# Four graph layers on one core: layer 2's two log maps of neighbouring blocks as one on 128x8, layer 3's last small chain on VectorE, and layer 3's row work 24 units apart

**Trace summary.** One profiled execution on the slowest core, in us unless ns is written; L12 is line 12 of the kernel. 1 busy time (PEld: TensorE's weight loads), 2 busy tenths in 40 slices (PEclk: granted clock), 3 DMA queues, 4 the chain that ended last, 5 costly groups with the idle time before them and its releaser, 6 DMA issues.

```text
span 1472.6 us, 22624 instructions
## 1 busy us (share of the span) xinstructions
PE 1283.5 (87%) x8198; PEld 1090.2 (74%) x8198; DVE 1167.8 (79%) x1993; ACT 1063.2 (72%) x1932; POOL 398.2 (27%) x887
## 2 busy tenths in 40 slices
PE   5377998999947998998899899999999989999990
PEld 3256776888847988888888888777788767777780
DVE  3879996688779999999999567777777766777772
ACT  3457777677758998998899557766666766777662
POOL 0011002000000101101110103666555542665546
PEclk9779998999977999999999999999999999999995
DMA  9999875889964444444444536555656455567620
GB/s 326 395 383 371 347 276 204 313 314 354 351 266 172 172 172 145 151 171 165 172 172 172 228 124 257 234 225 223 259 224 229 172 229 229 229 246 300 236 62 14
DMA packets 80719, 341.84 MB, mean 232 GB/s; under 512 B 3680, under 2 KB 13024, under 8 KB 73440
## 3 DMA queue, kind: packets, MB, share of 16 engines
q1 hardware_dynamic: 67216, 315.11, 56.4%
q10 hardware_dynamic: 13392, 25.30, 4.5%
HBM read 313.13 MB, written 27.26 MB: 231 GB/s over the span
## 4 chain that ended last, share of the span: by engine, by line
PE 36%; DVE 32%; POOL 17%; DMA 6%; issue 4%; SPq 3%; ACT 2%; POOLq 0%; ACTq 0%
POOL ps L1390 8%; PE TP L623 6%; PE TP L535 6%; DVE ring L1277 5%; DVE ring L1267 5%; DVE R L1273 4%; DMA ring<-in_adj_dram 4%; PE OT L557 4%; PE OT L559 4%; PE OT L558 4%; PE OT L646 3%; PE OT L647 3%; PE OT L648 3%; DVE e_beside L1277 3%; DVE e_beside L1267 2%
## 5 line engine op out<-in xcount | busy, mean ns | idle before, releaser
L684 PE MATMUL OT<-H,ET 128*128 128x128 f32 x2048 | 284.8, 283 | 41.0 <-ACT ET L943 39.7
L684 PEld LDWEIGHTS OT<-H,ET 128*128 128x128 f32 x2048 | 250.8, 193 | 65.8 <-ACT ET L943 62.0
L832 ACT ACTIVATE hi<-TP 128x512 fp32r<-128x512 f32 x256 | 152.4, 597 | 126.8 <-PE TP L535 126.1
L1115 DVE TENSOR_TENSOR lo<-TP,hi 128x512 fp32r<-128x512 f32 x256 | 175.1, 687 | 67.5 <-ACT hi L832 65.8
L1068 DVE TENSOR_TENSOR lo<-TP,hi 128x512 fp32r<-128x512 f32 x256 | 172.7, 687 | 66.9 <-ACT hi L762 64.2
L762 ACT ACTIVATE hi<-TP 128x512 fp32r<-128x512 f32 x256 | 151.7, 597 | 95.2 <-PE TP L623 84.9
L535 PE MATMUL TP<-idf,ring 128*128 128x128 f32 x1280 | 191.8, 272 | 0.0
L535 PEld LDWEIGHTS TP<-idf,ring 128*128 128x128 f32 x1280 | 159.5, 140 | 41.9 <-issue 0.2
L623 PE MATMUL TP<-idf,ring 128*128 128x128 f32 x1024 | 159.5, 280 | 21.1 <-DMA ring<-in_adj_dram 21.0
L623 PEld LDWEIGHTS TP<-idf,ring 128*128 128x128 f32 x1024 | 132.4, 145 | 59.6 <-DMA ring<-in_adj_dram 16.6
L943 ACT ACTIVATE ET<-TP 128x512 f32<-128x512 f32 x256 | 143.2, 629 | 12.5 <-PE TP L669 12.4
(11 more groups left out here) (197 smaller groups left out, 3016.5 us busy)
## 6 DMA issues: line engine op xcount, KB each, us to landing
ring<-in_adj_dram SPq DMA_DIRECT2D x120, 2048.0 KB, 8.9
ring<-at_scratch SPq DMA_DIRECT2D x24, 2048.0 KB, 7.9
at_scratch<-ring ACTq DMA_DIRECT2D x24, 1024.0 KB, 10.8
ring<-in_adj_dram SPq DMA_DIRECT2D x4, 1024.0 KB, 7.6
H<-in_L_gnn_inlayer_dram SPq DMA_DIRECT2D x2, 1024.0 KB, 8.2
e_beside<-in_L_gnn_inlayer_dram SPq DMA_DIRECT2D x2, 1024.0 KB, 13.4
out_dram<-X SPq DMA_DIRECT2D x8, 256.0 KB, 7.0
W<-in_L_gnn_W_dram ACTq DMA_DIRECT2D x1, 128.0 KB, 4.1
```

What stands on the lines that cost most here:

```text
L684: mm = pe.matmul(OT[i // R4][:, r * P:(r + 1) * P], ET[:, g % BUFS, k, :], H[:, g * R4 + k, :], start=(g == 0 and k == 0), stop=(g == GROU ...
L832: act.activation(HI[n % DEEP].rearrange("p (r m) -> p r m", r=R4), src, ACT.Copy)\
L1115: dve.tensor_tensor(LO[n % DEEP].rearrange("p (r m) -> p r m", r=R4), src, HI[n % DEEP].bitcast(F32).rearrange("p (r m) -> p r m", r=R4), ...
```

**Old kernel.**

| what | value |
|---|---|
| time, median of 3 runs | 1473.35 us |
| profiled execution: its own time, and its span | 1474.38 us, 1472.6 us |
| busy over the span: TensorE, VectorE, ScalarE, GpSimd | 87%, 79%, 72%, 27% |
| TensorE busy of the 40 us from 940 (layer 2) | 37.17 us |
| TensorE busy of the 40 us from 1300 (layer 3) | 37.79 us |
| TensorE busy of the 40 us from 1380 (layer 3) | 40.00 us |
| last block: last product ends | 1434.7 us |
| last block: ScalarE starts to copy its sums (L837), behind squares of the block before | 1435.91 us |
| last block: ScalarE's squares of `pq` end (L841) | 1440.9 us |

**Task.**

```python
def _norm(v):          return jnp.maximum(jnp.linalg.norm(v, axis=-1, keepdims=True), EPS)
def log_map_zero(y):   n = _norm(y); return jnp.arctanh(jnp.clip(n, 0.0, MAX_TANH)) * y / n
def exp_map_zero(v):   n = _norm(v); return jnp.tanh(n) * v / n
def h_add(x, y):
    xy, x2, y2 = ...   # row sums of x*y, x*x, y*y
    num = (1.0 + 2.0 * xy + y2) * x + (1.0 - x2) * y
    den = 1.0 + 2.0 * xy + x2 * y2
    return num / jnp.maximum(den, EPS)
def h_mul(x, W):       return exp_map_zero(log_map_zero(x) @ W)

x = x + _L2_gnn_ref(h, adj, L2_gnn_weight)
h = jnp.maximum(_layernorm(x, axis=-1), 0.0)
# layer 3
g = h_add(h_mul(h, embed), embed_bias)
neigh = exp_map_zero(adj @ log_map_zero(g))
out = h_add(h_mul(jnp.concatenate((h, neigh), axis=1), layer), layer_bias)
x = x + out
```

**Patch.** Layer 2: the first log map of block 0 is done ahead; for blocks 0 to 6 the second log map waits for the squares of the next block's `h` and is done with that block's first one, on 128x8 (`sq13` to `sc01`); `late2`, which uses it, moves from offset 53 to 62, for all but the last block. Layer 3: the row work of neighbouring blocks is at least 24 units apart instead of 28 (in layer 3 `BASE` was 319, 347, 375, 403, 431, 459, 487, 515 and is 319, 343, 367, 391, 416, 448, 480, 512). The last block's chain is issued on VectorE, with three square roots left on GpSimd. The first of these stands inside block 6's mix, and the other two behind it. Block 6's final sum (`mobius`) moves from offset 38 to 46, which is behind `last_map` and ahead of the last block's `W3`.

```diff
-        BASE[_g] = max(BASE[_g], BASE[_g - 1] + 28)
+        BASE[_g] = max(BASE[_g], BASE[_g - 1] + 24)
...
-TURN_H, EMBED_H, LOGS2, TAKE_PQ2, DOT2, TANH2, MOBIUS2, LOGS2B, LATE2 = 20, 23, 24, 26, 28, 33, 38, 49, 53
+TURN_H, EMBED_H, LOGS2, TAKE_PQ2, DOT2, TANH2, MOBIUS2, LATE2 = 20, 23, 24, 26, 28, 33, 38, 62
+LAST_LOGS2, LAST_LATE2 = 49, 53
 TAKE_PQ3, TANH3, LOGS3, W3, TANH3B, MOBIUS3 = 9, 14, 18, 23, 33, 38
+LAST_MAP, LAST_MIX, MOBIUS3_BEFORE = 12, 30, 46
...
+            def settled(n, ins):
+                ins.then_inc(last_step, 1)
+                dve.wait_ge(last_step, n)
+
+            def last_map():
+                root0, root1, nth, th, nrc, g, n2, t, q, far, inv = (last[:, i, :] for i in (0, 1, 2, 4, 6, 9, 10, 11, 12, 13, 14))
+                dve.wait_ge(root_done, 1)
+                dve.tensor_scalar(nth, root0, H_EPS, None, ALU.max).then_inc(last_nth, 1)
+                dve.wait_ge(last_nth, 1)
+                settled(1, dve.reciprocal(g, nth))
+                dve.wait_ge(last_th, 1)
+                settled(2, dve.tensor_tensor(g, g, th, ALU.mult))
+                settled(3, dve.tensor_tensor(n2, g, g, ALU.mult))
+                settled(4, dve.tensor_tensor(n2, n2, sq1[:, :], ALU.mult))
+                dve.tensor_tensor(n2, n2, cols_of(nh2, BLOCKS - 1), ALU.add).then_inc(last_n2, 1)
+                dve.wait_ge(root_done, 2)
+                dve.tensor_scalar(nrc, root1, H_EPS, MAX_TANH, ALU.max, ALU.min).then_inc(last_nrc, 1)
...
+                dve.wait_ge(last_ln, 1)
+                settled(16, dve.tensor_tensor(t, last[:, 7, :], last[:, 8, :], ALU.subtract))
+                settled(17, dve.tensor_tensor(t, t, inv, ALU.mult))
+                settled(18, dve.tensor_tensor(sc0[:, :], t, q, ALU.add))
+                dve.tensor_tensor(sc1[:, :], sc0[:, :], g, ALU.mult).then_inc(coef_ready, 1)
+
+            def last_mix():
+                root, nth, th, g, xy, x2, a, d = (last[:, i, :] for i in (15, 3, 5, 9, 10, 11, 12, 13))
+                dve.wait_ge(root_done, 3)
+                dve.tensor_scalar(nth, root, H_EPS, None, ALU.max).then_inc(last_nth, 1)
...
+                settled(30, dve.tensor_scalar(x2, x2, -1.0, 1.0, ALU.mult, ALU.add))
+                dve.tensor_tensor(be[:, :], x2, d, ALU.mult).then_inc(mix_ready, 1)
+
             def post3(s, j):
+                if s == BLOCKS - 1 and j == LAST_MAP:
+                    last_map()
+                if s == BLOCKS - 1 and j == LAST_MIX:
+                    last_mix()
...
-                mobius(hv[:, :, :], lB, s, s + (BLOCKS + 1), None, j - MOBIUS3)
-                if j == MOBIUS3 + 3:
+                at = MOBIUS3_BEFORE if s == BLOCKS - 2 else MOBIUS3
+                mobius(hv[:, :, :], lB, s, s + (BLOCKS + 1), None, j - at)
+                if j == at + 3:
...
+            def last_root(k, src, ready, value):
+                pool.wait_ge(ready, value)
+                pool.tensor_tensor(last[:, (0, 1, 15)[k], :], src, half[:, FIRST], ALU.pow).then_inc(root_done, 1)
...
+                if root_last:
+                    last_root(0, sq1[:, :], sq1_ready, 2 * BLOCKS)
+                ch.tt(d, d, mone[:, FIRST], ALU.pow)
...
             def post2(s):
-                pool.wait_ge(sq1_ready, s + 1)
-                ch = Chain(s * PER2)
-                log_map(ch, sc0[:, :], sq1[:, :], s * 2 + 1)
                 mix(ch, sq2[:, :], y2[:, 0:1], sc0[:, :], s + 1, s + 1, s + 1)
                 if s < BLOCKS - 1:
                     root(3, s + 1)
-                pool.wait_ge(sq3_ready, s + 1)
-                log_map(ch, sc1[:, :], sq3[:, :], s * 2 + 2, s_ready, s + 1)
+                    pool.wait_ge(sq1_ready, s + 2)
+                    pool.wait_ge(sq3_ready, s + 1)
+                    log_map(ch, sc01[:, :], sq13[:, :], s + 2, BOTH, s_ready, s + 1)
+                else:
+                    pool.wait_ge(sq3_ready, s + 1)
+                    log_map(ch, sc1[:, :], sq3[:, :], s + 2, SECOND, s_ready, s + 1)
...
-            for s in range(0, BLOCKS):
+            for s in range(0, BLOCKS - 1):
                 post3(s)
+            last_root(1, last[:, 10, :], last_n2, 1)
+            last_root(2, sq2[:, :], sq2_ready, 2 * BLOCKS)
```

More of the change, by code:

```diff
@@ L171, in build @@
         nhalf = sb("nhalf", [P, TILES])
-        half = sb("half", [P, R4])
+        half = sb("half", [P, 2 * R4])
         one = sb("one", [P, R4])
-        mone = sb("mone", [P, R4])
+        mone = sb("mone", [P, 2 * R4])
         deg = sb("deg", [P, TILES])
@@ L190, in build @@
         rcp = sb("rcp", [P, R4])
-        sq1 = sb("sq1", [P, R4])
+        sq13 = sb("sq13", [P, 2 * R4])
+        sq1, sq3 = sq13[:, 0:R4], sq13[:, R4:2 * R4]
         sq2 = sb("sq2", [P, R4])
-        sq3 = sb("sq3", [P, R4])
         dot = sb("dot", [P, R4])
-        ln1 = sb("ln1", [P, R4])
-        ln2 = sb("ln2", [P, R4])
+        ln1 = sb("ln1", [P, 2 * R4])
+        ln2 = sb("ln2", [P, 2 * R4])
         th = sb("th", [P, R4])
-        nrc = sb("nrc", [P, R4])
+        nrc = sb("nrc", [P, 2 * R4])
         nth = sb("nth", [P, R4])
-        sc0 = sb("sc0", [P, R4])
-        sc1 = sb("sc1", [P, R4])
+        sc01 = sb("sc01", [P, 2 * R4])
+        sc0, sc1 = sc01[:, 0:R4], sc01[:, R4:2 * R4]
         al = sb("al", [P, R4])
         be = sb("be", [P, R4])
-        ps = sb("ps", [P, 8, R4])
+        ps = sb("ps", [P, 8, 2 * R4])
+        last = sb("last", [P, 16, R4])
         spare = sb("spare", [P, 3, SPARES])
@@ L315, in build @@
         pool_step = sem("pool_step")
+        root_done = sem("root_done")
+        last_step = sem("last_step")
+        last_n2 = sem("last_n2")
+        last_nth = sem("last_nth")
+        last_th = sem("last_th")
+        last_nrc = sem("last_nrc")
+        last_ln = sem("last_ln")
         bias_scaled = sem("bias_scaled")
@@ L346, in build @@
         SUMS_DMAS, CONST_DMAS = 5, 8
-        PER2 = 52
-        PER3 = 39
+        FIRST, SECOND, BOTH = slice(0, R4), slice(R4, 2 * R4), slice(0, 2 * R4)
         def tiles_of(t, s):
@@ L860, in take_pq, with logs @@
                 act.activation(pq[:, :, :], PQ[:, :, :], ACT.Copy).then_inc(pq_ready, 1)
-            def logs(n):
+            def logs(n, cols):
                 act.wait_ge(nrm_ready, n)
-                act.activation(ln1[:, :], nrc[:, :], ACT.Ln, bias=1.0)
-                act.activation(ln2[:, :], nrc[:, :], ACT.Ln, bias=1.0, scale=-1.0).then_inc(ln_ready, 1)
+                act.activation(ln1[:, cols], nrc[:, cols], ACT.Ln, bias=1.0)
+                act.activation(ln2[:, cols], nrc[:, cols], ACT.Ln, bias=1.0, scale=-1.0).then_inc(ln_ready, 1)
             def tanh(n):
@@ L870, in tanh, with last_tanh, last_logs @@
                 act.activation(th[:, :], nth[:, :], ACT.Tanh).then_inc(th_ready, 1)
-            L2_LOGS, L2_TANHS = 2 * BLOCKS, BLOCKS
+            def last_tanh(k):
+                act.wait_ge(last_nth, k + 1)
+                act.activation(last[:, 4 + k, :], last[:, 2 + k, :], ACT.Tanh).then_inc(last_th, 1)
+            def last_logs():
+                act.wait_ge(last_nrc, 1)
+                act.activation(last[:, 7, :], last[:, 6, :], ACT.Ln, bias=1.0)
+                act.activation(last[:, 8, :], last[:, 6, :], ACT.Ln, bias=1.0, scale=-1.0).then_inc(last_ln, 1)
+            L2_LOGS, L2_TANHS = BLOCKS + 1, BLOCKS
             def post2(s, j):
@@ L889, in post2 @@
                 if j == LOGS2:
-                    logs(s * 2 + 1)
+                    logs(s + 1, BOTH if s else FIRST)
                 if j == TANH2:
@@ L897, in post2 @@
                     squares(hv, sq3, sq3_ready, 1)
-                if j == LOGS2B:
-                    logs(s * 2 + 2)
+                if s == BLOCKS - 1 and j == LAST_LOGS2:
+                    logs(BLOCKS + 1, SECOND)
             def post3(s, j):
@@ L909, in post3 @@
                 if j == TANH3:
-                    tanh(s * 2 + (L2_TANHS + 1))
+                    if s < BLOCKS - 1:
+                        tanh(s * 2 + (L2_TANHS + 1))
+                    else:
+                        last_tanh(0)
                 if j == LOGS3:
-                    logs(s + (L2_LOGS + 1))
+                    if s < BLOCKS - 1:
+                        logs(s + (L2_LOGS + 1), FIRST)
+                    else:
+                        last_logs()
                 if j == W3 + 6:
@@ L918, in post3 @@
                 if j == TANH3B:
-                    tanh(s * 2 + (L2_TANHS + 2))
+                    if s < BLOCKS - 1:
+                        tanh(s * 2 + (L2_TANHS + 2))
+                    else:
+                        last_tanh(1)
             def gcn_passes():
@@ L1177, in post2 @@
                 mobius(pq[:, :, 0:F], eB, s, s + 1, pq_used, j - MOBIUS2)
-                late2(s, j - LATE2)
+                late2(s, j - (LATE2 if s < BLOCKS - 1 else LAST_LATE2))
             def bias_dot(src, bias, ready, n, part):
@@ L1214, in late2 @@
                                       ALU.subtract).then_inc(y_ready, 1)
```

(104 more changed lines are left out.)

**After the run.** New time over old: 1.0017, so close to no change.

| | before | after |
|---|---|---|
| time, median of 20 runs each | 1474.51 us (1470.75 to 1477.81) | 1476.91 us (1472.56 to 1480.06) |
| ratio after / before | | 1.0017, 95% interval 1.0009 to 1.0025 |
| profiled execution: its own time, span | 1474.38, 1472.6 us | 1472.56, 1470.7 us |

The change made the kernel slower by 0.17%, about 2.5 us: a small difference, but the interval of the ratio lies wholly above 1.

What follows compares the result with a forecast made beforehand. TensorE was taken to bound layers 2 and 3, and the last block's chain the end. Gains of 8.5 us at the end and 5 in layer 2, less 5 lost in layer 3, gave 8.5 us saved: 1465 us, between 1456 and 1475.

Steps and rivals of the forecast that it cites:

- 8.5 us gained at the end: After the last unit: first stretch 1.0 us, second 3.5 us, earlier root 2.9 us and earlier sums copy 1.1 us saved.
- 5 us gained in layer 2: Layer 2: merging two log maps removes a GpSimd chain per block and its waits, about 0.7 us a block saved.
- 5 us lost in layer 3: Layer 3's stream: 24-unit spacing undercuts GpSimd's turn; new waits, partly absorbed by TensorE, cost 5 us.
- The prediction's strongest rival: Layers 2 and 3: GpSimd's floor costs the full 12 us, merged map gives nothing, 1477 us; no chance of its own.
- TensorE's three-unit lead and faster catching up take part; I count 5 us lost: Layer 3's stream: TensorE's lead absorbs part of the at most 12 us of new waits, leaving 5 us lost.
- up to 12 us over four gaps between blocks: Layer 3: stream takes about 25.5 us at 24 units, so up to 3.2 us a block become new waits.
- The floor: GpSimd's row work in layer 3: shortest turn per block about 28.7 us, from 29.8 us at 28 units less 1.1.
- Both waits on which it was counted: Layer 2: ScalarE's for the norm, 9.4 us in 4, and VectorE's for the second scale, 8.7 us in 4.
- 4.0 forecast: The end: first root 2.9 us earlier, no longer blocked by block 6's mix, and ScalarE's sums copy 1.1 us earlier.
- 11.2 forecast: The end, first root to W3: about 8.5 us plus block 6's final sum, 2.7 us; 12.3 us before, 1.0 saved.
- from the second set of squares to the final sum 4.1 us, as forecast: The end's second stretch on VectorE: 1.05 + 14 x 0.2 plus Tanh, about 4.1 us; 3.5 us saved from 7.6.

**Why the prediction was wrong.**

Forecast was 1465 us, between 1456 and 1475, from 8.5 us gained at the end, 5 us gained in layer 2 and 5 us lost in layer 3. Measured was 1476.91 us against 1474.51 us, a ratio of 1.0017. The prediction's strongest rival named 1477 us, but that it came so close is luck: it had 12 us lost in layer 3 and nothing gained in layer 2, where the runs show more lost and about 4 us gained.

**The main cause of the outcome: the 24-unit spacing cost layer 3's stream 14.4 us, which ate the gains of the other parts.** With the spacing alone put back to 28 units, the changed kernel took 1463.3 us, 13.6 us less than with 24; with the spacing of 24 alone, the kernel before took 1489.6 us, about 15 us more. GpSimd works out the scalars per row of the blocks in one ordered chain. A block's turn there is 9.4 us of mix (the coefficients of the hyperbolic sum), 13.3 us of the next block's norms and log map, and 8.3 us until VectorE and ScalarE have used the scales and given back squares: 31.0 us in one turn at 24 units and 30.9 us in the next, with no idle time but the wait for the squares and 0.8 us for a `Tanh`. The stream would cover 24 units (a unit is 128 columns of `adj` against one block) in about 25.5 us, an estimate from the 29.7 us that 28 take with the wider spacing. The missing 5 us or so per block show as ScalarE waiting 3.6 us for a `Tanh` input and VectorE 2.4 us for a scale, in front of the units in their queues. When eleven instructions per log map were left out on GpSimd, and nothing on any other engine, the time fell by 10.6 us to 1466.33 us. That tells the chain from its rival, too much row work at once on VectorE and ScalarE. TensorE's clock was no rival of weight: 0.97 of full speed was granted in the 120 us of the loss against 0.99 at 28 units.

**The step that failed: "TensorE's three-unit lead and faster catching up take part; I count 5 us lost".** The prediction saw the loop and worked out its price, up to 12 us over four gaps between blocks (3.2 us each, which makes 12.8). Then it wrote more than half off, because TensorE multiplies three units behind the splits and would catch up. The runs show neither. The first of the four gaps took 23.9 us and lost nothing, since GpSimd's first mix began only behind it (1245.97 us); the next three took 31.4, 30.9 and 33.8 us, where the pace of the changed kernel with 28 units gives 25.5, 25.5 and 26.6 us. All four together took 120.0 us, against about 105 us for the same 97 units in the 28-unit kernel (read between its marks at 1308.74 and 1338.47 us). Nothing came back later: from there to the last product both kernels need 108 us, and TensorE is busy 39.9 of the 40 us from 1380. Why the lead did not help is a reading of these rows and was not tested by itself: three units can hide a single wait, but engines that wait in every block have no time to win the lead back.

**The floor was also too low.** It was read as 28.7 us from the spacing of 28, as the turn less its visible slack. That assumed that the wait between the two halves (6.5 us) stays as it is. At 24 units it grew to 8.3 us; the rest of the 2.3 us is in slower single instructions of GpSimd (the first power of a block took 1.54 us in place of 1.11). In the trace the next block's copy of sums (1269.06 us) and its eight projection matmuls (from 1273.30 us, 1.9 us) now lie inside that wait; at 28 units the copy came just after the squares (1282.29 us, in the trace of before). One turn of the changed kernel tells the two apart: where the spacing is 25 units, the copy lies inside the wait (1333.74 us), but the matmuls start only at 1336.16 us, behind the last split that the squares wait for, and the wait is 6.5 us again and the turn 29.1 us. The kernel before with the spacing of 24 alone repeats it (31.1, 31.0 and 29.4 us, the last with a wait of 6.5 us). So the 1.7 us are most likely the matmuls, ahead of the transposes in TensorE's queue. No run moved them alone, and with the shorter chain on GpSimd the turn at 25 units had a wait only 0.5 us shorter than the one before, so this stays open.

**Layer 2: direction right, size about right.** Forecast were 5 us from doing two log maps as one on 128x8. Alone (with the later place of `late2`, which was not tried apart) it gained 3.8 us by the medians, 5.0 us by the ratio (0.9966, interval 0.9954 to 0.9978), and 3.6 us in the trace. Both waits on which it was counted, 18.1 us in all, vanished, so most of them had been hidden behind TensorE. The merged map costs GpSimd little more than one of the two did: a 128x8 power takes 1.64 us where a 128x4 one takes 1.04, and a multiplication takes 0.20 us in both sizes.

**The end: right.** Forecast 8.5 us, measured 9.4 us (37.9 to 28.5 us from the last product to the end). The first root starts 3.9 us earlier behind the last product (4.0 forecast), from it to the last block's W3 (where VectorE first uses the scales) are 10.4 us (11.2 forecast), and from the second set of squares to the final sum 4.1 us, as forecast. Each piece is in the trace: small VectorE instructions start 0.20 us apart; the second root starts 1.3 us late, since the rest of block 6's mix is ahead of it (`n2` done at 1449.72, root at 1451.04 us); block 6's final sum takes 2.65 us ahead of the last block's W3 (1455.06 to 1457.71 us). But most of this gain did not need the narrow spacing. At 28 units the end took 30.1 us, so VectorE's chain is worth 7.8 us and the earlier neighbour only 1.6 us on top of it (4.1 us where the last chain was still GpSimd's). The two were priced as one, and so it went unseen that one part pays little and costs 14 us.

The small instructions bear out the Trainium skill, "VectorE: DVE Perf Modes", section on the TRN2 errata: it gives a fixed term of about 150 cycles for an instruction, which makes 0.156 us, an estimate with the 0.96 GHz of its table. The trace agrees: most take 0.16 to 0.18 us for 128x4 elements, on a chain where each waits for the one before.

**What to carry to other kernels.**

- When one engine serves successive blocks in order, add up its closed loop (its own work for both halves, plus the time that the others take to give back what the next half needs) and compare it with the pace asked of it. Here, with a pace of 25.5 us asked of a loop of 31 us, the difference was lost block after block; a lead of three units did not soften it, and GpSimd's busy share of 24% said nothing of it.
- Price each part of a change by itself, above all one that is there to help another. The cheaper kernel here was one constant away: 28 instead of 24 units gave 1463.3 us, 0.8% below before.

**What the runs showed that was not expected.**

- The turn of the loop is not fixed work plus fixed waits: the part outside GpSimd went from 6.5 us (28 units) to 8.3 us (24 units), and to 8.7 to 9.7 us when GpSimd's part was made 3.7 us shorter. Shortening one side of a loop is partly paid back on the other.
- One unit of spacing matters. In the changed kernel two turns at 24 units took 31.0 and 30.9 us, and the turn at 25 units 29.1 us, with eight small matmuls of the next block behind the splits in place of ahead of them. 25 or 26 units for all blocks were not tried.
- In this kernel ScalarE's table load (`ACT_TABLE_LOAD`, ahead of a `Tanh` that follows another function) costs 1.28 us and no more: in the last block it starts at 1461.06 us and `Tanh` starts at 1462.36 us. The Trainium skill, "ScalarE: Activation LUTs", section "What ACT_TABLE_LOAD costs", has the same 1283 ns and about 1380 ns of draining on top. No run here shows that second part: 0.02 us lie on either side of the load, and the measurement decides.
